# Queries and keys stored in the order (feature of the head, head), and half a stack fetched by three loads

**Profile.** One profiled execution on the slowest core, in us unless ns is written; L12 is line 12 of the kernel. 1 busy time (PEld: TensorE's weight loads), 2 busy tenths in 40 slices (PEclk: granted clock), 3 DMA queues, 4 the chain that ended last, 5 costly groups with the idle time before them and its releaser, 6 DMA issues. The chain is left out here.

```text
span 2854.5 us, 43894 instructions
## 1 busy us (share of the span) xinstructions
PE 2372.0 (83%) x12790; PEld 1253.3 (44%) x12839; DVE 1596.0 (56%) x4403; ACT 1288.2 (45%) x1996; POOL 641.1 (22%) x509
## 2 busy tenths in 40 slices
PE   6948989979389999997719998589969589999965
PEld 3413444456223333333619997356646222222233
DVE  6756767535377776771600000446635478878657
ACT  4714556626326665564103332123316347767721
POOL 4530101003421111211340000454433300000022
PEclk9968999989669999998859999699989779999977
DMA  3475766256945544521655554200005865555122
GB/s 132 159 151 80 120 107 95 54 171 207 203 70 84 89 75 75 80 41 49 212 168 191 177 179 145 66 23 0 0 28 194 203 84 86 101 84 87 34 69 66
DMA packets 254898, 302.46 MB, mean 106 GB/s; under 512 B 19600, under 2 KB 217744, under 8 KB 254608
## 3 DMA queue, kind: packets, MB, share of 16 engines
q1 hardware_dynamic: 211488, 223.33, 36.4%
q10 hardware_dynamic: 40176, 68.82, 8.3%
q0 software_dynamic: 3072, 8.39, 0.9%
HBM read 200.86 MB, written 98.44 MB: 105 GB/s over the span
## 5 line engine op out<-in xcount | busy, mean ns | idle before, releaser
L909 ACT ACTIVATE core_probs<-core_t 128x1024 f32<-128x1024 f32 (+3 forms) x768 | 680.6, 912 | 429.7 <-PE core_t L832 187.0
L785 PE MATMUL core_s<-core_ks,core_qs 96*128 96x512 bf16 (+3 forms) x1536 | 531.5, 383 | 180.3 <-DMA core_ks<-qk_split 87.1
L829 PE MATMUL core_t<-core_qs,core_ks 99*128 99x512 bf16 (+3 forms) x1536 | 479.8, 359 | 12.9 <-ACT core_probs L909 7.4
L986 DVE CUSTOM_DVE_ANT_0 core_scratch<-core_s,core_add_q 128x512 f32<-128x512 f32 x512 | 342.6, 690 | 168.3 <-PE core_s L785 134.5
L785 PEld LDWEIGHTS core_s<-core_ks,core_qs 96*128 96x128 bf16 x1536 | 128.3, 98 | 671.4 <-DVE core_rowmax L989 223.2
L989 DVE TENSOR_REDUCE core_rowmax<-core_s 128x1 f32<-128x512 f32 x512 | 334.7, 688 | 84.3 <-PE core_s L785 80.2
L816 PE MATMUL core_o<-core_probs,core_vs 128*32 128x512 f32 (+3 forms) x3072 | 371.5, 556 | 0.7 <-ACT core_probs L909 0.7
L986 DVE CUSTOM_DVE_ANT_0 core_scratch<-core_s,core_ahead_q 128x128 f32<-128x128 f32 (+3 forms) x512 | 235.0, 489 | 115.1 <-PE core_s L785 105.2
L747 POOL TENSOR_TENSOR core_negrest<-core_negmax,core_negpart 8x512 f32<-8x512 f32 x48 | 55.2, 1150 | 1047.8 <-ACT core_negpart L926 1047.8
L829 PEld LDWEIGHTS core_t<-core_qs,core_ks 99*128 99x128 bf16 x1536 | 150.0, 99 | 145.1 <-ACT core_probs L909 40.5
L1568 DVE TENSOR_TENSOR moe_y<-moe_bank,moe_b 128x256 f32<-128x256 f32 x39 | 16.6, 425 | 323.7 <-PE moe_bank L1509 323.7
(11 more groups left out here) (230 smaller groups left out, 3342.2 us busy)
## 6 DMA issues: line engine op xcount, KB each, us to landing
moe_w1t<-in_moe_w ACTq DMA_DIRECT2D x39, 1024.0 KB, 4.9
qk_split<-proj_parts SPq DMA_DIRECT2D x96, 384.0 KB, 2.7
core_qs<-qk_split SPq DMA_DIRECT2D x288, 128.0 KB, 4.7
core_ks<-qk_split SPq DMA_DIRECT2D x252, 128.0 KB, 7.6
v_heads<-proj_v SPq DMA_DIRECT2D x24, 1024.0 KB, 5.0
core_vs<-v_heads SPq DMA_DIRECT2D x24, 1024.0 KB, 10.9
attn_out<-core_attn SPq DMA_DIRECT2D x24, 512.0 KB, 3.4
proj_cx<-in_ctx ACTq DMA_DIRECT2D x16, 512.0 KB, 4.5
```

Source lines behind the costliest of these rows:

```text
L785: nc.tensor.matmul(s_bank[u % 2][:, 0:n], qs[par][0:SROWS, h, i * P:(i + 1) * P], ks[par][0:SROWS, h, 0:n], start=True, stop=True).then_in ...
L829: last = nc.tensor.matmul(out, ks[par][0:MROWS, h, kt * P:(kt + 1) * P], qs[par][0:MROWS, h, c0:N], start=True, stop=not masked)
L909: nc.scalar.activation(probs[s % 2][:, 2 * pair:2 * pair + 2, c0:N], t_bank[pair][:, :, c0:N], ACT.Exp, scale=scale).then_inc(s_exp[pair], 1)
L986: nc.vector.tensor_tensor_reduce(out=scratch[u % 2][:, 0:n], in0=s_bank[u % 2][:, 0:n], in1=add, scale=1.0, scalar=-3.0e38, op0=ALU.add, o ...
```

**Old kernel.**

- time of the profiled execution, its span: 2856.29 us, 2854.5 us
- TensorE matmul busy, VectorE busy, ScalarE busy: 83%, 56%, 45% of the span
- TensorE before the first score of a core phase (L785), waiting for the key stacks: 87.1 us in 3 waits
- the same wait in blocks 1, 2 and 5: 25.8, 30.3 and 31.1 us
- first key-stack load issued and first score, block 2: 751.2 and 767.3 us
- the same, block 5: 2253.8 and 2270.2 us
- queue q1: packets, MB, share of 16 engines: 211488, 223.33, 36.4%
- queue q10: packets, MB, share of 16 engines: 40176, 68.82, 8.3%
- `moe_w1t<-in_moe_w`, 1024 KB, issue to landing: 4.9 us median
- `proj_small<-in_bqk`, 2 KB, issue to landing: 6.2 us

**Computes.**

```
def _L0_attn_ref(x, Wq, Wk, Wv, Wo, q_scale, k_scale):      # block 1
    q = silu(x @ Wq.T); k = silu(x @ Wk.T); v = silu(x @ Wv.T)   # then split in heads
    r_q = norm(q, axis=-1); r_k = norm(k, axis=-1)
    scores = einsum(q / (r_q + EPS), k / (r_k + EPS)) * (r_q * q_scale) * (r_k * k_scale)
    out = softmax(where(causal, scores, -inf)) @ v
    return out @ Wo.T
def _L0_xattn_ref(x, ctx, ctx, mask, ...):                   # block 2
    q = split_heads(x @ Wq + bq); k = split_heads(ctx @ Wk + bk); v = split_heads(ctx @ Wv + bv)
    scores = where(mask, -1e15, einsum(q, k) / sqrt(16))
    return (softmax(scores) @ v) @ Wo + bo
# block 3: routed MLP; block 4: retention and MLP
# _L1_xattn_ref: block 5, as block 2 without a mask
# _L1_ffn_ref: block 6, quantised linear layer
```

**Modification.** The weight columns of queries and keys are copied on ScalarE, once in each projection phase, into the order (feature of the head, head), so that the products come out with a feature's 16 heads next to each other. `k.split` gets the shape [batch, q or k, part, feature, head, token], and the eight heads of a feature in a half lie in one run of 8 KB. Loads of one half go from 12 to 6: for queries a part is read repeatedly by a source with stride zero, for keys the parts stand one behind the other. The biases and factors are turned too: three copies of 512 elements from DRAM to DRAM of 4 bytes each at the head of the SyncE queue, and then four column loads of 128 elements of 4 bytes instead of one load in each projection phase. In block 1 the squares of the norms are summed over two tiles into 32 rows each for queries and keys instead of one tile into 32 rows, so that the factors take 64 partitions.

```
-Q_REPS = [(0, 0), (1, 0), (2, 0), (3, 1), (4, 1), (5, 2)]
-K_REPS = [(0, 0), (1, 1), (2, 2), (3, 0), (4, 1), (5, 0)]
+Q_REPS = [(0, 3, 0), (3, 2, 1), (5, 1, 2)]
+K_REPS = [(0, 3), (3, 2), (5, 1)]
...
 phase_start, SyncE, ahead of the loads of x:
+            for name, src in columns.items():
+                sp.dma_start(k.columns[name].rearrange("s (g p) -> (s g) p", p=P), src.rearrange("p j -> j p"), allow_slow_non_contiguous=True
+                             ).then_inc(k.columns_kept, 16)
...
 phase_project, SyncE:
-                if own:
-                    sp.dma_start(small[:, :], w["factors"]).then_inc(s_w, 16)
-                else:
-                    sp.dma_start(small[:, :], w["bqk"]).then_inc(s_w, 16)
+                sp.wait_ge(k.columns_kept, 16 * len(k.columns))
+                for j, (s, m) in enumerate(QK4):
+                    src = k.columns[tag][s].rearrange("(h e) -> e h", e=HD)[m * (HD // 2):(m + 1) * (HD // 2), :]
+                    sp.dma_start(small[:, j:j + 1], src, allow_slow_non_contiguous=True).then_inc(s_w, 16)
+                if not own:
                     sp.dma_start(bv[:, :], over_partitions(w["bv"])).then_inc(s_w, 16)
...
-                        sp.dma_start(k.split[ds(b, 1), s, :, m * P:(m + 1) * P, :].rearrange("b c p t -> p (b c) t"),
+                        sp.dma_start(k.split[ds(b, 1), s, :, m * (HD // 2):(m + 1) * (HD // 2), :, :].rearrange("b c e h t -> (e h) (b c) t"),
                                      parts[par][:, s, m, :, :]).then_inc(s_st[par], 16)
...
 phase_project, ScalarE, behind its wait for the weights:
+                for dst, src in ((wqe, wq), (wke, wk)):
+                    for c in range(KC):
+                        nc.scalar.activation(dst[:, c, :].rearrange("p (e h) -> p e h", h=H), src[:, c, :].rearrange("p (h e) -> p e h", e=HD),
+                                             ACT.Copy).then_inc(s_we, 1)
...
 phase_project, TensorE, block 1:
-                        for j in range(4):
-                            last = nc.tensor.matmul(ps[0][32 * j:32 * j + 32, :], head_of[:, :], square[j][:, :], start=True, stop=True)
+                        for j, (s, m) in enumerate(QK4):
+                            last = nc.tensor.matmul(ps[0][32 * s:32 * s + 32, :], head_of[:, :], square[j][:, :], start=(m == 0), stop=(m == 1))
...
 phase_core:
-        def stack_loads(eng, b, par, half, reps, s, dst):
-            for r, part in reps:
-                src = k.split[ds(b, 1), s, part, half * P:(half + 1) * P, :].rearrange("b (h e) t -> e (b h) t", e=HD)
-                eng.dma_start(dst[par][r * HD:(r + 1) * HD, half * 8:half * 8 + 8, :], src).then_inc(s_ld[half][par], 16)
+        def load_q(eng, b, par, half):
+            for r, n, part in Q_REPS:
+                src = k.split[ds(b, 1), 0, part, :, half * 8:half * 8 + 8, :].rearrange("b e h t -> b e (h t)").broadcast_to((n, HD, 8 * N))
+                eng.dma_start(qs[par][r * HD:(r + n) * HD, half * 8:half * 8 + 8, :].rearrange("e h t -> e (h t)"), src).then_inc(s_ld[half][par], 16)
+
+        def load_k(eng, b, par, half):
+            for r, n in K_REPS:
+                src = k.split[ds(b, 1), 1, 0:n, :, half * 8:half * 8 + 8, :].rearrange("b c e h t -> (b c e) (h t)")
+                eng.dma_start(ks[par][r * HD:(r + n) * HD, half * 8:half * 8 + 8, :].rearrange("e h t -> e (h t)"), src).then_inc(s_ld[half][par], 16)
...
-        k.split = scratch("qk_split", [B, 2, 3, D, N], BF16)
+        k.split = scratch("qk_split", [B, 2, 3, HD, H, N], BF16)
```

More of the change, by code:

```diff
@@ L38 @@
 ALLX = (0, 1)
-SEM_BASE, SEM_BANK = 99, 72
+SEM_BASE, SEM_BANK = 99, 68
 class Phase:
@@ L144, in before, with phase_start @@
     return (pair[0], it * each + each) if par else (pair[1], it * each)
-def phase_start(k, x_dram):
+def phase_start(k, x_dram, columns):
     nc = k.nc
@@ L155, in phase_start @@
     made = ph.sem("const_made")
+    k.columns = {name: nc.dram_tensor(f"columns_{name}", [2, D], F32, kind="Internal").ap() for name in columns}
+    k.columns_kept = k.ctx.enter_context(nc.semaphore("columns_kept", num=k.next_own_sem()))
     k.x_first, k.x_rest = (k.ctx.enter_context(nc.semaphore(name, num=k.next_own_sem())) for name in ("x_first", "x_rest"))
@@ L213 @@
 EPS_NORM = 1e-6
+NORMS = 64
 QK4 = [(0, 0), (0, 1), (1, 0), (1, 1)]
@@ L236, in phase_project @@
         ps = ph.banks()
-        wq, wk, wv = (ph.sb(x, [P, KC, D]) for x in ("wq", "wk", "wv"))
+        wq, wk, wv, wqe, wke = (ph.sb(x, [P, KC, D]) for x in ("wq", "wk", "wv", "wqe", "wke"))
+        s_we = ph.sem("weights_by_feature")
         small = ph.sb("small", [P, 4])
@@ L246, in phase_project @@
             square = [ph.sb(f"square{j}", [P, N]) for j in range(4)]
-            root, ratio, factor = (ph.sb(x, [P, N]) for x in ("root", "ratio", "factor"))
+            root, ratio, factor = (ph.sb(x, [NORMS, N]) for x in ("root", "ratio", "factor"))
             head_of = ph.sb("head_of", [P, 32])
@@ L264, in phase_project @@
         s_st = ph.pair("stored")
-        w_all = 16 * (4 if own else 5)
+        w_all = 16 * (7 if own else 8)
         with nc.Block() as block:
@@ L293, in _ @@
                 if own:
[L295 to L301, removed]
+                    nc.gpsimd.memset(head_of[:, :], 0.0).then_inc(s_same, 1)
                 for p in ALLX:
@@ L353, in products @@
                     s, m = QK4[j]
-                    src, ww = (xnT, wq) if s == 0 else (xnT if own else cxT, wk)
+                    src, ww = (xnT, wqe) if s == 0 else (xnT if own else cxT, wke)
                     pe.wait_ge(*before(s_ev, it, par, 4))
@@ L368, in spread_factors @@
                         pe.wait_ge(s_sc[par], it * 4 + j - 1)
-                    nc.tensor.matmul(ps[6 + j % 2][:, :], spreadT[:, j, :], factor[:, :], start=True, stop=True).then_inc(s_bc[par], 1)
+                    nc.tensor.matmul(ps[6 + j % 2][:, :], spreadT[0:NORMS, j, :], factor[:, :], start=True, stop=True).then_inc(s_bc[par], 1)
                 pe.wait_ge(s_w, w_all)
@@ L382, in _ @@
                         pe.wait_ge(s_spread, 7)
+                    if first:
+                        pe.wait_ge(s_we, 2 * KC)
                     pe.wait_ge(s_xnT[par], it * KC + KC)
@@ L519, in _ @@
                             act.wait_ge(*before(s_fac, it, par, 1))
-                        nc.scalar.activation(root[:, :], ps[0][:, :], ACT.Sqrt).then_inc(s_rt[par], 1)
+                        nc.scalar.activation(root[:, :], ps[0][0:NORMS, :], ACT.Sqrt).then_inc(s_rt[par], 1)
                 split(B // 2 - 1, 1, [])
@@ L571, in _ @@
                         dve.wait_ge(s_spread, 1)
-                        dve.wait_ge(s_same, 3)
+                        dve.wait_ge(s_same, 1)
+                        nc.vector.tensor_reduce(head_of[:, 0:H], k.ident[:, :].rearrange("p (e h) -> p h e", h=H), AX.X, ALU.add).then_inc(s_same, 1)
+                        dve.wait_ge(s_same, 2)
                         dve.wait_ge(s_w, w_all)
-                        for j in range(4):
-                            nc.vector.tensor_scalar(spread[:, j, 32 * j:32 * j + 32], head_of[:, :], small[:, j:j + 1], None,
+                        for j, (s, m) in enumerate(QK4):
+                            nc.vector.tensor_scalar(spread[:, j, 32 * s:32 * s + 32], head_of[:, :], small[:, j:j + 1], None,
                                                     ALU.mult).then_inc(s_spread, 1)
@@ L666, in load_stacks @@
                 def load_stacks(half, b, par):
-                    stack_loads(sp, b, par, half, Q_REPS, 0, qs)
-                    stack_loads(sp, b, par, half, K_REPS, 1, ks)
+                    load_q(sp, b, par, half)
+                    load_k(sp, b, par, half)
                 def load_values(b, par):
@@ L684, in _ @@
                         if par == 0:
-                            stack_loads(sp, 0, 0, half, Q_REPS, 0, qs)
+                            load_q(sp, 0, 0, half)
                         else:
@@ L960, in _ @@
                 for half in range(2):
-                    stack_loads(act, 0, 0, half, K_REPS, 1, ks)
+                    load_k(act, 0, 0, half)
                 split_high(0, 0, 0, 0)
@@ L1998, in build @@
         k.slots_out = scratch("slots_out", [SLOTS * P, D], F32)
-        phase_start(k, a["x"])
+        phase_start(k, a["x"], dict(proj0=a["factors0"], proj1=a["bqk1"], proj2=a["bqk2"]))
         phase_project(k, "proj0", dict(q=a["wq0"], k=a["wk0"], v=a["wv0"], factors=a["factors0"]))
```

**Predicted.** Core phase starts were taken to wait for batch 0's stacks, with the maxima bounding TensorE in block 2. Gain 27 us and cost 13 us: 2855.8 - 27 + 13 = 2842 us, range 2828 to 2854.

**Effect.** Change in run time: +2.4%.

The changed kernel takes 2923.75 us (median of 4 runs, 2923.3 to 2925.21); the kernel before took 2854.97 us in the same comparison. The ratio is 1.024, with a 95% interval of 1.0223 to 1.0258: 69 us slower, where 14 us faster was forecast. The profiled execution has a span of 2921.9 us against 2854.5 us.

The account below looks back on a forecast made before the run.

Parts of the forecast that it names:

- 24 packets on each engine at 250 ns, stacks there 9 to 11 us after issue: Core phase start: 8 KB packets estimated at 250 ns, 6 us for 24 per engine; with latency, stacks there after 9 to 11 us.
- the gain of 6.5 us in each of blocks 1 and 5: Start of the core phases of blocks 1 and 5: stacks of batch 0 land sooner, saving 6.5 us in each.
- The mask comes forward by 14 us: Block 2: shorter queue brings GpSimd's mask, queued behind the stacks, and the first maximum forward by some 14 us.
- 1536 packets of 4 bytes cost about 6 us at the start: Program start: 96 packets per engine ahead of x, at 55 to 60 ns, delay first statistics and weights by about 6 us.
- Four column loads cost 2 us in each projection phase: Three projection phases: four column loads for one end the wait for weights, adding some 2 us in each.
- The copies of weights hide beneath the transposes: Projection phases: weight copies on ScalarE hide beneath the transposes but for about 1 us in all.
- Later stack loads stand behind no wait worth naming, so halving them buys nothing: Stack loads after batch 0 of a core phase: no wait worth naming there, so halving them gains nothing.
- The way to a slower kernel that the prediction named: Tiny packets cost 25 us at start, 5 us per projection phase, mask not forward: about 2868 us; chance of slower 0.08.

**Why the prediction was wrong.**

The main cause of the slower kernel is that the query loads of 48 and 32 partitions did not use all 16 DMA engines. Their source has the repeats, 3 or 2, as its outermost dimension. With them the first score of a core phase started 23 to 24 us after the first load was issued, and for the last 8 us of that the mean share of the 16 engines that was busy was about 0.19, at some 79 GB/s. With six query loads of 16 partitions instead, and all else kept, the wait was 16 us, the share stayed at 1.03, and the kernel took 2881.6 instead of 2923.75 us: 42 of the 69 us. A kernel with loads of the same shape that read no row twice kept the wait of 23.5 to 23.9 us, so the re-reading of the same rows is not the reason. Loads of 48 and 32 partitions whose source begins with 48 or 32 rows, as the keys have, had all but landed by then. The prediction had dealt the packets evenly over the 16 engines.

The second cause is the three copies of single elements ahead of x: without them and with all else kept, the kernel took 2891.5 us, 32 us less, and the first product started 24.9 us earlier. The gains of 42 and 32 us make more than 69, as both hold some 7 us in block 1's core phase that go with a lower granted clock in the changed kernel's profiled run.

The Trainium skill states the rule in "DMA: Bandwidth & Descriptors", section "Why a DMA increments its semaphore by 16 and not by 1": the number of engines that a DMA uses is the largest up to 16 that divides the outermost size above 1 of both its sides. By that rule a load of 48 partitions with a source of 3 times 16 rows runs on 3 engines, and the measured share of 0.19 = 3/16 agrees.

Point by point, as the prediction had it:

- "24 packets on each engine at 250 ns, stacks there 9 to 11 us after issue." This step failed, in three ways. The packets were not spread evenly, as above. The time of a packet was mis-sized: with six query loads and all engines busy, 156 GB/s moved in runs of 8 KB, which is an estimated 0.84 us of one engine for each and not 0.25. The prediction had extended it from the average of all kinds of loads, while the stack loads before the change, at 132 to 136 GB/s in runs of 1 KB, work out at 0.12 us a packet and not 0.08. And the bytes were counted together, although the first score waits for the first halves alone and for the slower queue. Of the 3.1 MB of both stacks, which the prediction took to land in those 16 us, 2.06 MB had moved by the first score of block 1 before the change; with the six query loads in runs of 8 KB it was 2.51 MB, but 1.56 MB of it were keys of both halves and only 0.93 MB was on the queue of the awaited queries. So the first score came 15.6 to 16.4 us after issue, against 15.7 to 16.4 us before the change, and the gain of 6.5 us in each of blocks 1 and 5 did not come. Whether a more even order of the two queues would bring a part of it was not run.
- The Trainium skill, "SBUF — State Buffer", section "Door 1: The DMA port swizzle (why `[64,N]` ≈ `[32,N]`)", says that bandwidth depends on how many of 16 ports the written partitions reach. The traces don't contradict it: while x is loaded into 128 partitions 348 GB/s move, and with all loads of a stack writing few partitions (48 at most) 150 to 175 GB/s with six query loads, up to 224 GB/s with the merged ones. No run here tells it from other reasons.
- "The mask comes forward by 14 us." The link was right: the mask stands behind the query loads and sets block 2's first maximum. With those loads on few engines it went the wrong way, 43.8 instead of 36.1 us after the first issue; with six query loads it was 30 us. So 6 us were there, not 14.
- "1536 packets of 4 bytes cost about 6 us at the start." This term was mis-sized by a factor of four: without the copies the first product started 24.9 us earlier. The step that failed is the pricing by the engines' time for 96 packets each. With the 128 features as the outermost dimension of the copies, instead of four columns, the first statistics of x still came 15.0 us late (25.5 us in the changed kernel), and from 6 to 15 us the engines were busy for only 4 to 14%. What holds x back there stays open.
- "Four column loads cost 2 us in each projection phase." Too high. Without the copies the first transpose was 0.3 us later than before, and the projection phases of blocks 2 and 5 take 1.0 and 0.1 us longer.
- "The copies of weights hide beneath the transposes." Right: without the copies from DRAM the first product started at 22.3 us, 0.9 us earlier than before the change.
- The prediction left out the sums of squares. Four matmuls into four blocks of 32 rows had overlapped; two after two into the same block do not, which is 15.3 instead of 8.5 us of TensorE's busy time in block 1's projection. What of it reaches the kernel's time is not shown: put back into four blocks they took 8.5 us again, but the projection took 161.3 instead of 161.6 us, as TensorE waited 12.7 instead of 8.6 us for the factors. Before the change it took 155.9 us; the rest of that growth is not explained. Issued alternately the matmuls still took 1.91 us a batch, so why they don't overlap stays open.
- "Later stack loads stand behind no wait worth naming, so halving them buys nothing." It bought nothing, but slower they cost: all four kernels that kept the uneven loads spent 4.3 to 4.7 us of TensorE's time in block 1 waiting for the rows of maxima that share the queues, and the kernels with six query loads none; block 1's core phase after its first score took 396 to 397 us in three of the four, and 392 to 393 us with six query loads. On top of it the changed kernel's profiled run had a mean granted clock of 0.91 there, where all others had 0.93 or 0.94, and took another 7 us. What brought the clock down in that run wasn't isolated.
- The way to a slower kernel that the prediction named was tiny copies at 25 us, 5 us more in each projection phase and a mask that does not come forward, about 2868 us. The 25 us were right, but only a third of the loss. The 5 us did not come (1.0 and 0.1 us in blocks 2 and 5), and the sum is wrong by its own terms: 2855.8 - 13 + 25 + 15 + 1 makes 2884 us. The imbalance of the loads was not thought of.

With the copies, the uneven query loads and the shared sums all undone, the kernel took 2853.2 us, a ratio of 0.9988 (0.9976 to 1.0001) to the kernel before. So the loss lies in these three together, and of the intended gain nothing is left that is clear of the noise. The loads and the copies alone make 42 and 32 less the 7 us that both contain, 67 of the 69 us; a kernel with only these two undone was not run.

**What to carry to other kernels.**

Before loads are merged, see what the outermost dimension of each side becomes: here a count of 3 or 2 in front of 16 rows put the whole transfer on few DMA engines, and a busy share that sits at a small fraction of one while an engine waits is how the profile shows it. What a longer run per packet brings is read from the rate of the very loads in question (here 132 to 136 GB/s in runs of 1 KB, 150 to 175 GB/s in runs of 8 KB), and not from an average over other loads; and then from which bytes the first consumer waits for, and on which queue they are, since here the first score came 16 us after issue with either. Copies made of single elements should not stand in a queue ahead of the data that the program begins with: here 1536 of them cost 25 us.

**What the runs showed that was not expected.**

- DRAM to DRAM copies of 1536 elements of 4 bytes delayed the load queued behind them by 25 us with four columns as their outermost dimension, and by 15 us with the 128 features, in which case the engines were nearly idle from 6 to 15 us.
- A few engines alone move more each: 79 GB/s on three sixteenths of the engines is 26 GB/s for one, while with all 16 busy on the same stacks it was 156 / 16 = 10 GB/s.
- Sums of squares into two shared blocks of 32 rows took 1.92 us a batch, into four blocks 1.06 us, with the same number of instructions; but 6.8 us less of busy time shortened the phase by no more than 0.3 us.
- With runs of 8 KB on both queues the key loads, of 48 partitions at most, moved 1.56 MB while the query loads of 16 partitions moved 0.93 MB; with equal loads of 16 partitions and 1 KB runs the two queues had moved 0.99 and 1.04 MB.
